# Compressed interaction network in three layers: two accumulator banks for layer 1, a stacked product for two chunks, and another order on ScalarE

## The chip, the cores and the metric

One core of one Trainium2 chip runs the whole program. The metric is the device time of one execution in microseconds, lower being better; the time before is the median of three runs. Engines are named as in the profile: PE (TensorE matmul), PEld (its weight load), DVE (VectorE), ACT (ScalarE), POOL (GpSimd), SP (SyncE, which here only issues DMAs).

## The reference

```python
for i, (W, b) in enumerate(zip(Ws, bs)):          # x: 512 samples, 32 fields, 32 dims
    z = jnp.einsum('bhd,bmd,ohm->bod', h, x, W.reshape(O, H, F))
    z = jax.nn.relu(z + b[None, :, None])
    if i < n_layers - 1:
        half = O // 2
        h, direct = (z[:, :half, :], z[:, half:, :])
    else:
        direct = z
    directs.append(direct)
out = jnp.sum(jnp.concatenate(directs, axis=1), axis=-1)
```

There are three layers, with 128, 128 and 1 outputs. Each forms all products of a hidden row (32 fields in layer 0, 64 hidden rows after) with a field, contracts them with the weights, adds a bias and takes the ReLU. Half of the 128 outputs goes on as hidden rows; the other half (the direct outputs) is summed over the 32 dims.

## The kernel before, in words

The 512 x 32 columns (sample, dim) are cut into 32 **chunks** of 512 columns. For a chunk, products stand on partitions: a tile is 128 products by 512 columns, and a **granule** is four tiles. Granule (i, 0) is layer 0 of chunk i + 1; granules (i, 1) to (i, 4) are layer 1 of chunk i, two with the hidden rows in one arrangement (`h1[:, 0]`) and two in the other (`h1[:, 1]`). Layer 0 has one more, smaller tile, the **stack** (field m with field m + 16): 32 rows, written three times one under another so that one matmul gives its three partial products. Layer 2 is eight small matmuls for two chunks, into `u`.

A tile is contracted in one of two ways. A **whole** tile is one fp32 matmul, two records of PE in the trace. A **split** tile is first cut into a high and a low part in fp32r and takes three matmuls of one record each: high by high weights, high by low weights, low by high weights (L257, L258, L270). ACT makes the high part (`hi`, L515, one instruction for all split tiles of a granule), POOL the low part (`lo`, L505). `SPLIT` says how many tiles of each granule are split: 3, 2, 3, 2, 3. In granule 3 one more is split without POOL: DVE writes its product into a PSUM bank (`prod_d`, L378), ACT makes `hi_d` of it (L520), DVE `lo_d` (L385).

All five engines run lists of instructions in order, written out by hand, and wait on semaphores. A granule goes through them thus:

- DVE multiplies (L372), into one of five places of a ring (`prod`); the place must have been left by PE's granule five earlier (L370). Fields come from `xn` (near rotations, ring of three) or `xf` (far ones, ring of two); in layer 0 the other factor is a copy of the fields in PSUM (`fields4`, L569, made by ACT).
- ACT makes `hi`, POOL makes `lo`, PE contracts (function `contract`, L246).
- ACT takes the results out of the accumulators: `leave_hidden0(i, 0)` (two instructions, L535) and `leave_hidden0(i, 1)` (four, L540) write the hidden rows `h1` of chunk i; `leave_direct0(i)` (L546) the direct rows; `leave_hidden1` (L556) and `leave_direct1` (L561) the same for layer 1.

There is one accumulator for layer 0 (`acc0`) and one for layer 1 (`acc1`). So PE may start layer 0 of the next chunk only when `leave_hidden0(i, 1)` and `leave_direct0(i)` are done (L327, L328), and layer 1 of chunk i only when `leave_direct1(i - 1)` is (L337 to L340).

The order on **ACT** for chunk i (L579 to L598) is: hidden0 (i, 0), hi (i, 0), hidden0 (i, 1), stack's high part (L524), direct0 (i), hi (i, 1), hi (i, 2), copy of the fields of chunk i + 2, hi (i, 3) with hi_d, hidden1 and direct1 of chunk i - 1, hi (i, 4).

The order on **DVE** for chunk i (L446 to L474) is: product (i, 0), stack product (L450), products (i, 1) and (i, 2), stack's low part (L419), and in odd chunks here the sum of the direct rows of two chunks, then products (i, 3) with prod_d, (i, 4), lo_d, and in odd chunks layer 2's small steps (L433, L435). The sum waits for the direct rows of this very chunk:

```python
if i % 2 and j == 2:
    dve.wait_ge(direct0_ready, i + 1)
    if i > 1:
        dve.wait_ge(direct1_ready, i - 1)
    sum_direct(i // 2, slice(0, P) if i > 1 else slice(0, HALF))
```

SP issues the loads, each behind a wait for the products that read the place last (L227 to L239).

Of the kernel before, what the change touches and what calls it, by code (L numbers as in the profile page):

```python
# [5 lines left out]
F32 = mybir.dt.float32  # L6
# [5 lines left out]
P = 128  # L12
# [11 lines left out]
T0 = GROUP + 1  # L24
T1 = 2 * ROT
X4, NEAR, STACK = 0, 1, 1 + GROUP
NEAR_TILES = STACK + 1
# [9 lines left out]
OPENING_SPLIT = ((0, 0, 2, 2, 2), (3, 2, 2, 2, 3))  # L37

CLOSING_SPLIT = (0, 3, 3, 3, 3)
# [4 lines left out]
DVE_GRANULE = 3  # L44
DVE_TILES = 1
LEAVE1_AFTER = RING - 2
# [3 lines left out]
def dve_split(i, j):  # L50
    return DVE_TILES if i and j == DVE_GRANULE else 0

# [6 lines left out]
def cin_kernel(nc, x_near, x_far, x_cols, w0_straight, w0_mirrored, b0, w1, b1, w2, b2, ident, pick_b, out):  # L59
# [18 lines left out]
    with ExitStack() as ctx:  # L78
# [33 lines left out]
        hi_d = sb("hi_d", [P, DVE_TILES, CHUNK], F32R)  # L112
        lo_d = sb("lo_d", [P, DVE_TILES, CHUNK], F32R)
        stack = sb("stack", [3 * FIELDS, CHUNK], F32R)
# [16 lines left out]
        prod_d = psum("prod_d", [P, DVE_TILES, CHUNK])  # L131

        w0_loaded = [sem(f"w0_loaded{part}") for part in range(2)]
# [7 lines left out]
        xf_loaded = [sem(f"xf_loaded{place}") for place in range(XF_RING)]  # L141
        xt_loaded = [sem(f"xt_loaded{place}") for place in range(2)]
        w0_summed = sem("w0_summed")
        w_hi_ready = sem("w_hi_ready")
        w_lo_ready = sem("w_lo_ready")
# [6 lines left out]
        lo_d_ready = sem("lo_d_ready")  # L152
        stack_prod_ready = sem("stack_prod_ready")
# [27 lines left out]
        def _(sp):  # L181
# [23 lines left out]


            load_near_part(0, 0, NEAR + 1, opening_loaded[0])
            load_w0(0, slice(0, 1))
            load_w0(1, slice(1, T0))
            load_near_part(0, NEAR + 1, NEAR + 3, opening_loaded[1])  # L210
            load_near_part(0, NEAR + 3, NEAR_TILES, xn_loaded[0])
            sp.dma_start(b0s[:, :], b0).then_inc(b0_loaded, 16)
            load_near_part(1, 0, NEAR + 1, opening_loaded[2])
            load_near_part(1, NEAR + 1, NEAR_TILES, xn_loaded[1])
            load_w1(0)
# [6 lines left out]
            load_far(1)  # L222
            load_xt(0)
# [3 lines left out]
            for i in range(chunks):  # L227
                if i + XN_RING <= last:
                    sp.wait_ge(prod_ready, number(i, 3) + 1)
                    if i:  # L230
                        sp.wait_ge(prod_d_ready, i)
# [13 lines left out]
        def _(pe):  # L245
            def contract(i, j, acc, w, w_hi, w_lo, closes):  # L246
# [12 lines left out]
                if parts_d:  # L259
                    pe.wait_ge(hi_d_ready, i)  # L260
                    for t in range(parts_d):
                        pe.matmul(acc[:, :], w_hi[whole + t], hi_d[:, t, :], start=False, stop=False)  # L262
                        pe.matmul(acc[:, :], w_lo[whole + t], hi_d[:, t, :], start=False, stop=False)  # L263
                    pe.wait_ge(lo_d_ready, i)
                    for t in range(parts_d):
                        pe.matmul(acc[:, :], w_hi[whole + t], lo_d[:, t, :], start=False, stop=False)  # L266
# [18 lines left out]
            def opening(i, acc):  # L285

                for t in range(GROUP):
                    if i == 0 and t < 2:
                        pe.wait_ge(w0_summed, t + 1)
# [5 lines left out]
                pe.wait_ge(stack_prod_ready, i + 1)  # L295
                pe.matmul(acc[:, :], w0a[0:FIELDS, GROUP, :], first_stack[:, :], start=False,  # L296
# [12 lines left out]
            def turn(half, summed):  # L309
                pe.wait_ge(direct_summed, summed)  # L310
                rows = slice(half * HALF, (half + 1) * HALF)
                for r in range(4):
                    start = half * B_PAIR + r
                    mm = pe.transpose(acc1[:, (half * 4 + r) * HALF:(half * 4 + r + 1) * HALF], sums[rows, start:start + samples - 3:4],
# [5 lines left out]
            for i in range(chunks):  # L320
# [3 lines left out]
                elif i < last:  # L324
# [4 lines left out]
                    if i == 1:  # L329
                        pe.wait_ge(w_lo_ready, 2)  # L330
# [4 lines left out]
                if i == last:  # L335

                    pe.wait_ge(h1_ready, 6 * chunks)  # L337
                    pe.wait_ge(direct0_ready, chunks)
                elif i:

                    pe.wait_ge(h2_ready, i)
                    pe.wait_ge(direct1_ready, i)
                for j in range(1, GRANULES):
                    if i == 0 and j in (1, 3):
                        pe.wait_ge(w1_loaded[j // 2], 16)
                    if i == 0 and j in (2, 3):

                        pe.wait_ge(w_lo_ready, j + 1)
                    layer1(i, j, acc0 if i == last else acc1)
# [4 lines left out]
                    if i == last and j == 2:  # L354

                        pe.wait_ge(h2_ready, i)
                        pe.wait_ge(direct1_ready, i)
# [6 lines left out]
            pe.matmul(fields4[:, 0:4], z2[:, :], pick_bs[:, :], start=True, stop=True).then_inc(z2_final, 1)  # L364

        @block.vector
        def _(dve):
# [7 lines left out]
            def multiply_d(i, fields, by):  # L375
                if i > 1:
                    dve.wait_ge(lo_d_ready, i - 1)
                dve.tensor_tensor(prod_d[:, :, :], fields[:, GROUP - DVE_TILES:, :],  # L378
                                  by.unsqueeze(1).broadcast_to([P, DVE_TILES, CHUNK]), ALU.mult).then_inc(prod_d_ready, 1)

            def make_lo_d(i):
                dve.wait_ge(hi_d_ready, i)
                if i > 1:
                    dve.wait_ge(granule_done, number(i - 1, DVE_GRANULE) + 1)
                dve.tensor_tensor(lo_d[:, :, :], prod_d[:, :, :], hi_d[:, :, :].bitcast(F32),  # L385
                                  ALU.subtract).then_inc(lo_d_ready, 1)

            def layer0(n, i):
                dve.wait_ge(xn_loaded[i % XN_RING], near_loads(i))
                dve.wait_ge(fields4_ready, i - 1)  # L390
                multiply(n, xn[:, i % XN_RING, NEAR:NEAR + GROUP, :], fields4[:, :])
# [5 lines left out]
            def opening(i):  # L397

                for t in range(GROUP):
                    if t == 0:  # L400
                        dve.wait_ge(opening_loaded[2 * i], 16)
                    elif i == 0 and t < GROUP - 1:
# [5 lines left out]
                    if i == 0 and t == 0:  # L408
                        sum_w0(1, slice(1, T0))
                if i:  # L410

                    dve.wait_ge(granule_done, 1)
                dve.tensor_tensor(first_stack[:, :], xn[0:FIELDS, i, STACK, :], xn[0:FIELDS, i, X4, :],
                                  ALU.mult).then_inc(stack_prod_ready, 1)

            def make_stack_lo(i):
                dve.wait_ge(stack_hi_ready, i)
                rows = slice(2 * FIELDS, 3 * FIELDS)
                dve.tensor_tensor(stack[rows, :], spare[rows, :], stack[rows, :].bitcast(F32),  # L419
# [19 lines left out]
            opening(0)  # L439
            mid = slice(FIELDS, 2 * FIELDS)  # L440
            dve.wait_ge(w_hi_ready, 1)
            dve.tensor_tensor(w0_hi[mid, GROUP, :], w0a[mid, GROUP, :], w0_hi[mid, GROUP, :].bitcast(F32),
                              ALU.subtract).then_inc(w_lo_ready, 1)
# [220 lines left out]
```

## Time and profile before

| | |
|---|---|
| time, median of 3 runs | 525.14 us (524.86 to 525.51) |
| the profiled execution | 525.03 us, span 523.1 us |
| busy share of the span | PE 97%, POOL 92%, DVE 88%, ACT 85%, PEld 66% |
| chain that ended last | PE 95%, all else 1% or less each |
| HBM read | 87.79 MB, DMA engines 43.6% busy |

The span runs from the first to the last instruction on the core; 1.9 us of the execution lie around it. An engine's busy share counts its compute instructions alone. The chain is followed back from the last instruction, at each step to what released it, so 95% for PE says that for nearly the whole span nothing but the matmuls ahead held back the next one.

### The profile page before, as it was taken

Reading aid. Unit: us, or ns where it says so; the run is one execution under the profiler, and the core shown is the slowest. Engines: PE = TensorE matmul, PEld = TensorE weight load, DVE = VectorE, ACT = ScalarE, POOL = GpSimd, SP = SyncE. Lnnn points to the kernel's source line nnn. Section 1 sums busy time; section 2 is a strip of 40 time slices with the busy share of each in tenths; the row PEclk is TensorE's granted clock in tenths of the full one; section 3 lists DMA queues with packets and bytes.
Section 4 is the critical chain, followed back from the end, with each engine's and each line's share of the span. In section 5 each row is a group of like instructions: output and inputs, shape, how many; then the busy total and the mean of one; then the engine's idle time right before and its main releaser. Section 6 shows DMA issues by size and latency. Waiting matters only on the chain.

```text
span 523.1 us, 5439 instructions
## 1 busy us (share of the span) xinstructions
PE 508.2 (97%) x1890; PEld 346.3 (66%) x1890; DVE 459.2 (88%) x346; ACT 446.1 (85%) x542; POOL 479.0 (92%) x164
## 2 busy tenths in 40 slices
PE   3989999999999999999999999999999999999996
PEld 1356766767667676766767676677666767676674
DVE  4899898989989899998989999999898989999762
ACT  1789989898998989889898998989899898998951
POOL 0399999999999999999999999999999999999991
PEclk9999999999999999999999999999999999999999
DMA  7945555342555424455433455534355542442000
GB/s 268 415 198 202 202 212 200 138 165 111 208 202 210 184 96 158 177 211 202 171 154 107 192 202 211 200 112 159 143 211 202 203 165 91 178 187 91 0 1 20
DMA packets 13850, 88.40 MB, mean 169 GB/s; under 512 B 2176, under 2 KB 4608, under 8 KB 5760
## 3 DMA queue, kind: packets, MB, share of 16 engines
q1 hardware_dynamic: 13824, 88.06, 43.6%
q8 instruction: 15, 0.25, 0.2%
q14 instruction: 11, 0.09, 0.1%
HBM read 87.79 MB, written 0.26 MB: 168 GB/s over the span
## 4 chain that ended last, share of the span: by engine, by line
PE 95%; ACT 1%; DMA 1%; issue 1%; DVE 1%; POOL 0%; SPq 0%; DVEq 0%; ACTq 0%
PE acc L252 31%; PE acc L270 18%; PE acc L257 18%; PE acc L258 18%; PE u L305 3%; PE acc L266 1%; PE acc L263 1%; PE acc L262 1%; PE acc L333 1%; DMA xn<-in_x_near 1%; PE acc L294 1%; ACT h L540 0%; POOL w_lo L499 0%; DVE prod L406 0%; ACT h L535 0%
## 5 line engine op out<-in xcount | busy, mean ns | idle before, releaser
L505 POOL TENSOR_TENSOR lo<-prod,hi 128x1536 fp32r<-128x1536 f32 (+1 forms) x157 | 473.2, 3062 | 12.7 <-ACT hi L515 12.7
L515 ACT ACTIVATE hi<-prod 128x1536 fp32r<-128x1536 f32 (+1 forms) x157 | 202.7, 1309 | 38.1 <-DVE prod L372 35.9
L257 PE MATMUL acc<-hi,w_hi 128*128 128x512 f32 x407 | 222.9, 548 | 0.0
L372 DVE TENSOR_TENSOR prod<-xf,h 128x2048 f32<-128x2048 f32 x64 | 146.3, 2286 | 24.7 <-PE acc L270 22.4
L252 PE MATMUL acc<-prod,w1s 128*128 128x512 f32 x328 | 162.6, 595 | 2.2 <-issue 1.3
L258 PE MATMUL acc<-hi,w_lo 128*128 128x512 f32 x407 | 160.3, 394 | 0.0
L372 DVE TENSOR_TENSOR prod<-xn,h 128x2048 f32<-128x2048 f32 x64 | 129.7, 2026 | 7.1 <-PE acc L270 3.9
L270 PE MATMUL acc<-lo,w_hi 128*128 128x512 f32 x407 | 120.3, 395 | 0.0
L257 PEld LDWEIGHTS acc<-hi,w_hi 128*128 128x128 f32 x407 | 76.7, 189 | 48.3 <-issue 35.5
L258 PEld LDWEIGHTS acc<-hi,w_lo 128*128 128x128 f32 x407 | 76.7, 189 | 48.1 <-issue 37.4
L270 PEld LDWEIGHTS acc<-lo,w_hi 128*128 128x128 f32 x407 | 77.0, 189 | 18.5
L540 ACT ACTIVATE h<-acc,b0s 32x512 f32<-32x512 f32 x124 | 80.0, 645 | 3.1
L252 PEld LDWEIGHTS acc<-prod,w1s 128*128 128x128 f32 x328 | 60.4, 189 | 31.8 <-issue 20.3
L372 DVE TENSOR_TENSOR prod<-xn,fields 128x2048 f32<-128x2048 f32 x30 | 68.5, 2283 | 3.7 <-PE acc L333 3.6
L535 ACT ACTIVATE h<-acc,b0s 64x512 f32<-64x512 f32 x62 | 40.4, 651 | 8.8 <-PE acc L296 7.3
L252 PE MATMUL acc<-prod,w0a 128*128 128x512 f32 x60 | 30.6, 591 | 0.0
L556 ACT ACTIVATE h<-acc,b1s 64x512 f32<-64x512 f32 (+1 forms) x33 | 21.9, 666 | 7.9 <-PE acc L270 7.5
L385 DVE TENSOR_TENSOR lo_d<-prod_d,hi_d 128x512 fp32r<-128x512 f32 x31 | 21.2, 685 | 2.0 <-ACT hi_d L520 1.9
L561 ACT ACTIVATE direct<-acc,b1s 64x512 f32<-64x512 f32 x31 | 21.3, 686 | 0.9 <-DVE sums L424 0.2
L546 ACT ACTIVATE direct<-acc,b0s 64x512 f32<-64x512 f32 x31 | 21.3, 688 | 0.8
L424 DVE TENSOR_REDUCE sums<-direct 128x32 f32<-128x1024 f32 (+2 forms) x18 | 20.9, 1160 | 1.2 <-ACT direct L561 0.7
L419 DVE TENSOR_TENSOR stack<-spare,stack 32x512 fp32r<-32x512 f32 x30 | 20.6, 688 | 0.9
(51 smaller groups left out, 270.4 us busy)
## 6 DMA issues: line engine op xcount, KB each, us to landing
xn<-in_x_near SPq DMA_DIRECT2D x30, 1536.0 KB, 6.4
xf<-in_x_far SPq DMA_DIRECT2D x32, 1024.0 KB, 6.7
xn<-in_x_near SPq DMA_DIRECT2D x4, 512.0 KB, 5.8
xt<-in_x_cols SPq DMA_DIRECT2D x16, 128.0 KB, 6.1
xn<-in_x_near SPq DMA_DIRECT2D x1, 1024.0 KB, 9.5
w1s<-in_w SPq DMA_DIRECT2D x2, 512.0 KB, 10.7
out<-w0b_res SPq DMA_DIRECT2D x1, 258.0 KB, 2.8
w0a<-in_w_straight SPq DMA_DIRECT2D x1, 256.0 KB, 3.8
```

The source lines that it names most:

```text
L252: mm = pe.matmul(acc[:, :], w[t], prod[:, place, t, :], start=closes[0] and t == parts, stop=closes[1] and not parts and t == GROUP - 1)
L257: pe.matmul(acc[:, :], w_hi[t], hi[:, place, t, :], start=False, stop=False)
L258: pe.matmul(acc[:, :], w_lo[t], hi[:, place, t, :], start=False, stop=False)
L270: mm = pe.matmul(acc[:, :], w_hi[t], lo[:, place, t, :], start=False, stop=closes[1] and t == parts - 1)
L372: dve.tensor_tensor(prod[:, n % RING, 0:whole, :], fields[:, 0:whole, :], by.unsqueeze(1).broadcast_to([P, whole, CHUNK]), ALU.mult).then_ ...
L505: pool.tensor_tensor(lo[:, place, some, :], prod[:, place, some, :], hi[:, place, some, :].bitcast(F32), ALU.subtract).then_inc(lo_ready, 1)
L515: act.activation(hi[:, n % RING, some, :], prod[:, n % RING, some, :], ACT.Copy).then_inc(hi_ready, 1)
L535: act.activation(h1[half * HALF:(half + 1) * HALF, 0, :], acc[0:HALF, :], ACT.Relu, bias=b0s[0:HALF, :]).then_inc(h1_ready, 1)
L540: act.activation(h1[q * FIELDS:(q + 1) * FIELDS, 1, :], acc[of, :], ACT.Relu, bias=b0s[of, :]).then_inc(h1_ready, 1)
L546: act.activation(direct[0:HALF, i % 2 * CHUNK:(i % 2 + 1) * CHUNK], u[HALF:P, :] if i == 1 else acc0[HALF:P, :], ACT.Relu, bias=b0s[HALF:P ...
L556: act.activation(h2[i % 2 * HALF:(i % 2 + 1) * HALF, some], acc[0:HALF, some], ACT.Relu, bias=b1s[0:HALF, :]).then_inc(h2_ready, 1)
L561: act.activation(direct[HALF:P, i % 2 * CHUNK:(i % 2 + 1) * CHUNK], acc1[HALF:P, :], ACT.Relu, bias=b1s[HALF:P, :]).then_inc(direct1_ready, 1)
```

## The change

- **Banks.** Layer 1 has two accumulators, used by turns, so that PE waits for the outputs of chunk i - 2 and no longer of i - 1. The bank is won by joining two: the copy of the fields and the stack product share one (`shared`).
- **Stack.** One stack product serves two chunks (16 rows of each, by three copies), with two weight tiles that pick the chunk. Its operands come by a load of their own (`x_pair`, 384 KB for two chunks), and the near load of a chunk falls from six tiles (1536 KB) to five (1280 KB). ACT copies one operand into `shared` (`copy_pair`), DVE multiplies there in place, ACT makes the high part, DVE the low part: in odd chunks only.
- **Split by DVE.** Granule 1 too has one tile whose low part DVE makes (`DVE_GRANULES`), so one whole tile fewer a chunk.
- **ACT's order** for chunk i becomes: hidden0 (i, 0), hi (i, 0), copy_pair (odd), hi (i, 1) with hi_d, stack's high part (odd), hidden0 (i, 1), hi (i, 2), direct0 (i), hi (i, 3) with hi_d, copy of the fields of chunk i + 2, hi (i, 4), hidden1 and direct1 of chunk i - 1.
- **Opening and closing.** The first loads are cut in other pieces, the low parts of layer 1's weights are made in quarters, one tile more of chunk 0 is split, one fewer of the last.

```diff
-OPENING_SPLIT = ((0, 0, 2, 2, 2), (3, 2, 2, 2, 3))
-CLOSING_SPLIT = (0, 3, 3, 3, 3)
+OPENING_SPLIT = ((0, 1, 2, 2, 2), (3, 2, 2, 2, 3))
+CLOSING_SPLIT = (0, 2, 3, 3, 3)
-DVE_GRANULE = 3
-DVE_TILES = 1
-LEAVE1_AFTER = RING - 2
+DVE_GRANULES = (1, 3)
...
 def dve_split(i, j):
-    return DVE_TILES if i and j == DVE_GRANULE else 0
+    return int(i > 0 and j in DVE_GRANULES)
...
-        acc1 = psum("acc1", [P, CHUNK])
-        fields4 = psum("fields4", [P, CHUNK])
-        spare = psum("spare", [P, CHUNK])
+        acc1 = [psum(f"acc1{place}", [P, CHUNK]) for place in range(2)]
+        shared = psum("shared", [P, CHUNK])
...
+                if i % 2 and (i + 3) // 2 < pairs:
+                    sp.wait_ge(stack_prod_ready, (i + 3) // 2)
+                    load_pair((i + 3) // 2, slice(0, STACKED))
...
-                    pe.wait_ge(stack_lo_ready, i)
-                    pe.matmul(acc0[:, :], w0_hi[0:3 * FIELDS, GROUP, :], stack[:, :], start=False,
+                    pe.wait_ge(stack_lo_ready, (i + 1) // 2)
+                    pe.matmul(acc0[:, :], w0_hi[0:STACKED, GROUP + (i + 1) % 2, :], stack[:, :], start=False,
                               stop=True).then_inc(granule_done, 1)
...
-                elif i:
-                    pe.wait_ge(h2_ready, i)
-                    pe.wait_ge(direct1_ready, i)
+                if i > 1:
+                    pe.wait_ge(h2_ready, i - 1)
+                    pe.wait_ge(direct1_ready, i - 1)
...
+            def make_stack_product(p):
+                dve.wait_ge(pair_ready, p)
+                dve.wait_ge(xp_loaded, 16 * (p + 1))
+                dve.tensor_tensor(shared[0:STACKED, :], shared[0:STACKED, :], xp[:, 1, :],
                                   ALU.mult).then_inc(stack_prod_ready, 1)
...
                 if 0 < i < last:
                     layer0(number(i, 0), i + 1)
-                    rows = slice(0, 3 * FIELDS)
-                    dve.tensor_tensor(spare[rows, :], xn[rows, (i + 1) % XN_RING, STACK, :], fields4[rows, :],
-                                      ALU.mult).then_inc(stack_prod_ready, 1)
                 for j in range(1, GRANULES):
...
                     if dve_split(i, j):
-                        multiply_d(i, fields, h1[:, which, :])
-                    if i and j == DVE_GRANULE + 1:
-                        make_lo_d(i)
-                    if 0 < i < last and j == 2:
-                        make_stack_lo(i)
+                        multiply_d(i, j, fields, h1[:, which, :])
+                    if i % 2 and i < last and j == 1:
+                        make_stack_product((i + 1) // 2)
+                    if i % 2 and i < last and j == 2:
+                        make_stack_lo((i + 1) // 2)
+                    if i and j - 1 in DVE_GRANULES:
+                        make_lo_d(i, j - 1)
                     if i % 2 and j == 2:
                         dve.wait_ge(direct0_ready, i + 1)
...
+            def copy_pair(p):
+                act.wait_ge(xp_loaded, 16 * (p + 1))
+                act.wait_ge(prod_ready, number(2 * p - 1, 0) + 1)
+                act.activation(shared[0:STACKED, :], xp[:, 0, :], ACT.Copy).then_inc(pair_ready, 1)
...
             for i in range(chunks):
                 leave_hidden0(i, 0)
                 if 0 < i < last:
                     make_hi(i, 0)
+                if i % 2 and i < last:
+                    copy_pair((i + 1) // 2)
+                if i:
+                    make_hi(i, 1)
+                else:
+                    w1_hi_half(0)
+                if i % 2 and i < last:
+                    make_stack_hi((i + 1) // 2)
                 leave_hidden0(i, 1)
-                if 0 < i < last:
-                    make_stack_hi(i)
+                if i == 0:
+                    make_hi(i, 1)
+                    w1_hi_half(1)
+                make_hi(i, 2)
                 leave_direct0(i)
-                if i == 0:
-                    w1_hi_half(0)
-                    w1_hi_half(1)
-                for j in range(1, GRANULES):
-                    if j == min(i, LEAVE1_AFTER + 1) and i:
-                        if i == 1:
-                            act.wait_ge(small_loaded, 16 * 3)
-                        leave_hidden1(i - 1, acc1)
-                        leave_direct1(i - 1)
-                    make_hi(i, j)
-                    if j == 2 and i + 2 <= last:
-                        copy_fields(i + 2)
+                make_hi(i, 3)
+                if i + 2 <= last:
+                    copy_fields(i + 2)
+                make_hi(i, 4)
+                if i:
+                    if i == 1:
+                        act.wait_ge(small_loaded, 16 * 3)
+                    leave_hidden1(i - 1, acc1[(i - 1) % 2])
+                    leave_direct1(i - 1, acc1[(i - 1) % 2])
```

## Rows read from the trace of the kernel before

**Rows 1.** The page: busy time of each engine

```profile
PE 508.2 (97%) x1890; PEld 346.3 (66%) x1890; DVE 459.2 (88%) x346; ACT 446.1 (85%) x542; POOL 479.0 (92%) x164
```

**Rows 2.** Stretches: start:end, length, busy of PE, PEld, DVE, ACT, POOL; clock

```profile
254.21:285.38 31.17, 31.17 (x120) 21.64 (x119) 28.58 (x22) 28.08 (x35) 30.23 (x11) 1.00 0.44 173
285.38:316.55 31.17, 31.17 (x119) 21.64 (x118) 28.68 (x22) 28.07 (x35) 30.09 (x11) 1.00 0.45 173
```

**Rows 3.** Timeline of PE (start, length): first matmuls of granules 1 to 4

```profile
257.38 1.88 PE L252 MATMUL acc<-prod,w1s 128*128 128x512 f32 x4
...
260.50 1.02 PE L252 MATMUL acc<-prod,w1s 128*128 128x512 f32 x2
...
263.44 1.02 PE L252 MATMUL acc<-prod,w1s 128*128 128x512 f32 x2
...
266.39 1.02 PE L252 MATMUL acc<-prod,w1s 128*128 128x512 f32 x2
```

**Rows 4.** Timeline of ACT: end of an even chunk, then an odd chunk

```profile
269.91 0.60 ACT L520 ACTIVATE hi_d<-prod_d 128x512 fp32r<-128x512 f32 x1
270.53 0.69 ACT L556 ACTIVATE h<-acc,b1s 64x512 f32<-64x512 f32 x1
271.24 0.69 ACT L561 ACTIVATE direct<-acc,b1s 64x512 f32<-64x512 f32 x1
271.95 1.49 ACT L515 ACTIVATE hi<-prod 128x1536 fp32r<-128x1536 f32 x1
273.47 1.33 ACT L535 ACTIVATE h<-acc,b0s 64x512 f32<-64x512 f32 x2
275.14 1.49 ACT L515 ACTIVATE hi<-prod 128x1536 fp32r<-128x1536 f32 x1 [0.35 <-DVE prod L372]
276.65 2.66 ACT L540 ACTIVATE h<-acc,b0s 32x512 f32<-32x512 f32 x4
279.25 0.58 ACT L524 ACTIVATE stack<-spare 96x512 fp32r<-96x512 f32 x1
279.86 0.69 ACT L546 ACTIVATE direct<-acc,b0s 64x512 f32<-64x512 f32 x1
280.57 2.44 ACT L515 ACTIVATE hi<-prod 128x1024 fp32r<-128x1024 f32 x2
283.03 0.60 ACT L569 ACTIVATE fields<-xn 128x512 f32<-128x512 f32 x1
284.95 1.06 ACT L515 ACTIVATE hi<-prod 128x1024 fp32r<-128x1024 f32 x1 [1.33 <-DVE prod L372]
```

**Rows 5.** Timeline of DVE: the same odd chunk, from product (i, 2) on

```profile
278.88 2.29 DVE L372 TENSOR_TENSOR prod<-xf,h 128x2048 f32<-128x2048 f32 x1 [0.66 <-PE acc L270]
281.20 0.69 DVE L419 TENSOR_TENSOR stack<-spare,stack 32x512 fp32r<-32x512 f32 x1
281.92 1.22 DVE L424 TENSOR_REDUCE sums<-direct 128x32 f32<-128x1024 f32 x1
283.17 1.75 DVE L372 TENSOR_TENSOR prod<-xn,h 128x1536 f32<-128x1536 f32 x1
...
285.67 2.29 DVE L372 TENSOR_TENSOR prod<-xf,h 128x2048 f32<-128x2048 f32 x1
```

**Rows 6.** Timeline of PE: the one stop for layer 1's outputs

```profile
85.41 1.96 PE L252 MATMUL acc<-prod,w1s 128*128 128x512 f32 x4 [0.76 <-ACT h L556]
```

**Rows 7.** Stretch with a gap of PE in chunk 0 (columns of rows 2)

```profile
20.00:34.83 14.83, 13.37 (x40) 7.14 (x40) 14.72 (x9) 12.49 (x16) 13.46 (x6) 1.00 0.85 343
```

**Rows 8.** Timeline of PE: the matmul behind that gap

```profile
28.53 1.96 PE L252 MATMUL acc<-prod,w1s 128*128 128x512 f32 x4 [1.34 <-issue]
```

**Rows 9.** Timeline of ACT: hidden0 of chunks 1 and 2

```profile
27.85 1.32 ACT L535 ACTIVATE h<-u,b0s 64x512 f32<-64x512 f32 x2
...
45.33 2.66 ACT L540 ACTIVATE h<-acc,b0s 32x512 f32<-32x512 f32 x4
```

**Rows 10.** Timeline of ACT: first step behind the last granule

```profile
516.25 0.83 ACT L556 ACTIVATE h<-acc,b1s 64x256 f32<-64x256 f32 x2 [5.55 <-PE acc L270]
```

More of the change, by code:

```diff
@@ L259, in contract @@
                 if parts_d:
[L260 to L266, printed above, removed]
+                    d, at = dve_number(i, j), dve_place(j)
+                    pe.wait_ge(hi_d_ready, d)
+                    pe.matmul(acc[:, :], w_hi[whole], hi_d[:, at, :], start=False, stop=False)
+                    pe.matmul(acc[:, :], w_lo[whole], hi_d[:, at, :], start=False, stop=False)
+                    pe.wait_ge(lo_d_ready, d)
+                    pe.matmul(acc[:, :], w_hi[whole], lo_d[:, at, :], start=False, stop=False)
                 if parts:
@@ L313, in turn @@
                     start = half * B_PAIR + r
-                    mm = pe.transpose(acc1[:, (half * 4 + r) * HALF:(half * 4 + r + 1) * HALF], sums[rows, start:start + samples - 3:4],
+                    mm = pe.transpose(acc0[:, (half * 4 + r) * HALF:(half * 4 + r + 1) * HALF], sums[rows, start:start + samples - 3:4],
                                       idents[rows, rows])
@@ L345, in _ @@
                         pe.wait_ge(w1_loaded[j // 2], 16)
-                    if i == 0 and j in (2, 3):
-                        pe.wait_ge(w_lo_ready, j + 1)
-                    layer1(i, j, acc0 if i == last else acc1)
+                    if i == 0:
+                        pe.wait_ge(w1_lo_ready, j)
+                    layer1(i, j, acc1[i % 2])
                     if j == U_AFTER and i and i % 2 == 0:
@@ L363, in _ @@
             pe.wait_ge(z2_ready, 1)
-            pe.matmul(fields4[:, 0:4], z2[:, :], pick_bs[:, :], start=True, stop=True).then_inc(z2_final, 1)
+            pe.matmul(shared[:, 0:4], z2[:, :], pick_bs[:, :], start=True, stop=True).then_inc(z2_final, 1)
         @block.vector
@@ L408, in opening, with make_stack_lo @@
                     if i == 0 and t == 0:
[L409 to L413, printed above, removed]
+                        sum_w0(1, slice(1, 3))
+                    if i == 0 and t == 2:
+                        sum_w0(2, slice(3, T0))
+            def make_stack_product(p):
+                dve.wait_ge(pair_ready, p)
+                dve.wait_ge(xp_loaded, 16 * (p + 1))
+                dve.tensor_tensor(shared[0:STACKED, :], shared[0:STACKED, :], xp[:, 1, :],
                                   ALU.mult).then_inc(stack_prod_ready, 1)
[L416 to L419, printed above, removed]
+            def make_stack_lo(p):
+                dve.wait_ge(stack_hi_ready, p)
+                rows = slice(2 * FIELDS, STACKED)
+                dve.tensor_tensor(stack[rows, :], shared[rows, :], stack[rows, :].bitcast(F32),
                                   ALU.subtract).then_inc(stack_lo_ready, 1)
@@ L478, in _ @@
             dve.wait_ge(granule_done, number(last, 4) + 1)
-            dve.tensor_scalar(direct[HALF:P, CHUNK:PAIR], acc0[HALF:P, :], b1s[HALF:P, :], 0.0,
+            dve.tensor_scalar(direct[HALF:P, CHUNK:PAIR], acc1[last % 2][HALF:P, :], b1s[HALF:P, :], 0.0,
                               ALU.add, ALU.max).then_inc(direct1_ready, 1)
@@ L620 @@
     rotated = [(lane + 4 * t + quadrant) % fields for t in range(ROT)]
-    near = np.stack([lane] + rotated[:GROUP] + [(lane + fields // 2) % fields], axis=1)
+    near = np.stack([lane] + rotated[:GROUP], axis=1)
     far = np.stack(rotated[GROUP:], axis=1)
@@ L624 @@
     x_far = np.ascontiguousarray(chunked[:, far]).reshape(-1, GROUP * CHUNK)
+    half = fields // 2
+    both = chunked.reshape(-1, 2, 2, half, CHUNK).transpose(0, 3, 2, 1, 4)
+    both = both.transpose(0, 3, 1, 2, 4).reshape(-1, fields, 2 * CHUNK)
+    x_pair = np.ascontiguousarray(np.tile(both, (1, 3, 1))).reshape(-1, 2 * CHUNK)
     w0 = np.asarray(L0_rec_W0).reshape(P, fields, fields)
@@ L628 @@
     mirrored = np.zeros((P, T0, P), w0.dtype)
-    for s in range(17):
-        m = np.arange(fields if s < 16 else fields // 2)
-        for copy in range(3 if s == 16 else 1):
-            rows = (s % 4 + copy) * fields + m
-            straight[rows, s // 4] = w0[:, m, (m + s) % fields].T
-            if s:
-                mirrored[rows, s // 4] = w0[:, (m + s) % fields, m].T
+    for s in range(16):
+        m = np.arange(fields)
+        rows = s % 4 * fields + m
+        straight[rows, s // 4] = w0[:, m, (m + s) % fields].T
+        if s:
+            mirrored[rows, s // 4] = w0[:, (m + s) % fields, m].T
+    m = np.arange(half)
+    for chunk in range(2):
+        for copy in range(3):
+            rows = copy * fields + chunk * half + m
+            straight[rows, GROUP + chunk] = w0[:, m, m + half].T
+            mirrored[rows, GROUP + chunk] = w0[:, m + half, m].T
     w1_all = np.asarray(L0_rec_W1).reshape(P, HALF, fields)
     w1 = np.zeros((P, T1, P), w1_all.dtype)
-    for j, (which, half) in enumerate(LAYER1):
+    for j, (which, far_tiles) in enumerate(LAYER1):
         for t in range(GROUP):
             h = lane + fields * ((quadrant + which) % 2)
-            w1[:, j * GROUP + t] = w1_all[:, h, rotated[half * GROUP + t]].T
+            w1[:, j * GROUP + t] = w1_all[:, h, rotated[far_tiles * GROUP + t]].T
     w2 = np.zeros((2, HALF, 2, fields), np.asarray(L0_rec_W2).dtype)
```

141 lines of the change are left out of this document (81 added, 60 removed).

## The prediction, made before the changed kernel was run

> **What bounds the kernel now.** I read the page's busy times first: PE is busy 97% of the span [rows 1]. Then two pairs of chunks in the middle, cut at the start of layer 0 of every second chunk: each takes 31.17 us, PE is busy in all of it, and the second repeats the first [rows 2]. So in the steady part the matmuls alone set the pace. ACT is busy 28.1, DVE 28.6 and POOL 30.1 to 30.2 us of the 31.17 [rows 2]. The timelines then show how the others follow. ACT goes from step to step with gaps of 0.02 us, except where it waits for a product: 0.35 us before the high part (i, 0) and 1.33 us before (i, 3) in this odd chunk [rows 4]. The second wait is the one to keep in mind. In odd chunks DVE puts the sum of the direct rows (281.92) between product (i, 2) and product (i, 3), so the latter starts 1.25 us after the sum, ends at 284.92, and ACT starts 0.03 us later [rows 4, 5]. That costs nothing now, as PE is far behind; and the sum itself waits for nothing, because ACT made direct0 at 279.86, while DVE was still at product (i, 2), which ended at 281.17 [rows 4, 5].
>
> **The change part by part.** All is costed against the profiled execution: span 523.1 and 1.9 around it, 525.0, which is 0.1 under the median of the runs.
>
> *Matmuls.* Granule 1 has two whole tiles and takes 3.12 us (257.38 to 260.50); granule 3, with one whole, two split and one split by DVE, takes 2.95 (263.44 to 266.39) [rows 3]. After the change granule 1 has the form of granule 3: 0.17 us less, in 31 chunks 5.3 us, and 30.83 for a pair. The stack's matmuls stay as many.
>
> *Second bank.* PE no longer waits for hidden1 and direct1 of the chunk just before. The trace has one such stop, 0.76 us [rows 6]. Gain at most 0.8 us, and only where PE is the bound.
>
> *Loads.* For two chunks 2 x 1280 + 384 = 2944 KB instead of 3072, and one more issue on SP. Its new wait, for the stack product, stands behind waits for later products of the same chunk, so it holds up nothing: the near and far loads behind it go as before. Zero.
>
> *ACT's work.* I price each step by its start to the next start [rows 4]: three-tile high part 1.52, hidden0 1.35 (two) and 2.60 (four), direct0, hidden1, direct1 0.71 each, two-tile high part 1.08 (1.06 and the gap), hi_d 0.62, stack 0.61, fields 0.62. The new copy_pair has no row; it lies between the stack's high part (0.58) and the copy of the fields (0.60), of which I take the latter, as it too goes from SBUF to PSUM: 0.62. A chunk is then 14.66 us (hi_d now twice), a pair 29.32 + 0.62 + 0.61 for copy_pair and stack = 30.55, just under PE's 30.83. With no waits ACT would still keep up.
>
> *ACT's order.* This decides. direct0 (i) moves behind hi (i, 2), and hi (i, 3) comes next on ACT. DVE's wait for direct0 (i) in odd chunks stays where it is: in front of the sum, with product (i, 3) queued behind the sum on DVE. So in every odd chunk a loop closes that no buffer loosens: ACT direct0 (i), DVE sum, DVE product (i, 3), ACT hi (i, 3). Between two neighbouring steps of ACT lie 1.25 for the sum (281.92 to 283.17), 1.75 for the product [rows 5] and three handovers, of which the one from DVE to ACT shows 0.03 [rows 4, 5]; less the 0.02 gap, ACT stands idle 3.04 us. DVE has nothing else to do in it: its low parts of the stack and of granule 1 are behind it by then. The idle time cannot be made up by running ahead, since both ends of it are steps of ACT.
>
> Three smaller waits follow from the same order, as hidden1 and direct1 no longer stand before hi (i, 4). Product (i, 4) starts 2.50 us after product (i, 3) and takes 2.29 [rows 5], so it ends 4.82 after that start; ACT meanwhile has hi (1.75 after it), hi_d and fields, 2.32, and waits 0.72 in the odd chunk. In the even chunk product (i, 3) starts with the end of hidden0 (i, 1), and ACT has hi (i, 2) and direct0 besides: it waits 0.29. And hi (i, 1) of an even chunk needs product (i, 1), which starts with the end of hidden0 (i, 0): 1.75 + 0.05 against 1.52 for hi (i, 0), a wait of 0.27; in an odd chunk copy_pair covers it.
>
> *Sum of a pair.* 30.55 + 3.04 + 0.72 + 0.29 + 0.27 = 34.87 us on ACT, against 31.17 now. PE (30.83), POOL (30.2) and DVE (28.6 less one stack product and one low part, plus two of each kind for granule 1, some 30) fit into that. PE now waits for direct0 before layer 0. direct0 of an even and of the next odd chunk end 16.2 us apart, and of the odd and the next even one 18.7; PE's two halves are 15.8 (with layer 2) and 15.0, so it waits about 0.3 and 3.7 us.
>
> What PE's clock makes of a wait of 3.7 us is not in the trace. The nearest row is a gap of 1.34 us in chunk 0 [rows 8]; in the stretch around it PE has 13.37 busy of 14.83 us and the granted clock is 1.00, the upper level [rows 7]. I take no loss; the upper bound is the last rival. The Trainium skill, page "TensorE: Matmul & The Clock Gate", section "Why this matters for your kernels", speaks against the change here: it asks for short gaps between bursts of matmuls, as the clock otherwise returns to its lower level. By the rows the sum stays 34.87 for a pair; by that rule it would be the last rival's.
>
> *Opening.* ACT starts hidden0 of chunk 1 at 27.85 now [rows 9], right behind the last high part of chunk 0. The steps of ACT before that are nearly the same, as are the loads in front of them, so I keep 27.85, within 2 us. From there by the prices above: chunk 1 is an odd chunk with a two-tile (i, 2), 19.2 us with its waits, and chunk 2 up to the end of hidden0 (2, 1) another 7.45: 54.5, where the trace of before has 47.9 (45.33 + 2.60) [rows 9].
>
> *The rest.* 14 pairs of 34.87 from chunk 2 to chunk 30: 488.2. Then PE sets the end: 2.3 to direct0 (30), some 28 for the nine granules left (30.83 less one layer 0), and the tail, which from the last matmul to the end of the span is 7.1 (6.85 from the row, 0.25 before it) [rows 10]: 37.4. Together 54.5 + 488.2 + 37.4 = 580.1, and 1.9 around it: **582 us**.
>
> **The rivals.**
>
> *PE stays the bound (faster).* If direct0 (i) were done before DVE comes to the sum, nothing of the loop would show: 525.0 - 5.3 - 0.8 = 519 us. For it speaks that the sum waits for nothing today, and that ACT without waits (30.55) fits under PE. The place where it is decided is the order of hi (i, 2) and direct0 (i): hi (i, 2) cannot start before product (i, 2) ends, so direct0 cannot end before 2.2 us after it, and DVE has only two short steps until then, low parts of 0.7 each (as 281.20) [rows 5]. It would need the wait to be for an earlier chunk, and the code asks for `i + 1`. 4%.
>
> *Only the large wait counts.* The three smaller ones sum to 1.28 and depend on a few tenths each: on steps that overlap, and on how early DVE starts. Without them a pair is 33.6, and the whole 582 - 15 x 1.28 = 563 us. The overlaps in rows 4 (two high parts in 2.46 where I count 2.60) speak a little for it. 9%.
>
> *The clock falls in PE's wait.* If each wait of 3.7 us put the clock at its lower level through the next layer 0, that granule would take twice its 3.2 us and the next chunk's product (i, 1), which waits for the granule behind it, would come about 2.4 us late: 14 x 2.4 more, 616 us. For it: the gap is longer than any that the trace shows between granules. Against it: it is one gap in 35 us, and PE has time to spare in the other half. 7%.
>
> **How the numbers follow.** The forecast has 79%; no change that can be measured, 1%, would need gains and losses to cancel. The range goes down to 556, which takes in the second rival with its prices 0.4 us less for a pair, and up to 606, which is 1 us more for a pair and ten of the 14 gaps of the third rival at half their price. A difference of about 0.2% is what a measurement of this kernel can tell. Faster has the first rival's 4%, same 1%, slower 95%.
>
> **What the profile would show.** Right: pairs of 34.9 us; in every odd chunk ACT idle about 3.0 us before a two-tile high part, released by DVE's product, and DVE idle about 2.5 us before the sum, released by ACT's direct0; PE's busy time about 30.8 for a pair, with its long wait before layer 0 of the next even chunk; granule 1 at 2.95. Wrong: a pair near 30.9 with PE always busy (first rival); ACT's waits for products near 3 us a pair and no more (second); weight loads and matmuls twice as long after PE's wait and a granted clock under 1 in the middle (third). It fails as a whole if ACT has that idle time and PE none.

## The result, and the profile after the change

The changed kernel takes 572.62 us (median of four, 570.63 to 574.16), against 525.33 for the kernel before in the same runs: ratio 1.0898 [1.0854, 1.0943], slower (in brackets, here and below, the 95% interval). The forecast was 582, its range 556 to 606. The profiled execution took 570.63 us, with a span of 568.8.

The page: busy time of each engine, and in the second line the granted clock in 40 slices (compare [rows 1]).

```profile
PE 517.4 (91%) x1921; PEld 356.2 (63%) x1921; DVE 457.3 (80%) x378; ACT 463.2 (81%) x574; POOL 481.8 (85%) x167
...
PEclk9997999989999899998999989998999989999898
```

No engine is busy for more than 91% of the span, and ACT, which will turn out to set the pace, for only 81%. Stretches of the kernel after, two neighbouring pairs, cut as in [rows 2] and with its columns:

```profile
259.33:293.96 34.63, 32.48 (x121) 22.66 (x121) 28.43 (x24) 29.19 (x37) 30.39 (x11) 0.96 0.42 152
293.96:327.63 33.67, 31.09 (x121) 21.95 (x121) 28.34 (x24) 29.14 (x37) 30.37 (x11) 0.99 0.42 156
```

A pair takes 34.63 or 33.66 us, by turns, against 31.17 before. The view of the waits says who waits for whom (us in total, times, longest):

```profile
ACT hi L543 <- DVE prod L392: 73.0, 80, 2.9
...
DVE sums L449 <- ACT direct L583: 34.6, 16, 3.0
```

ACT waits for products, and DVE for direct rows before its sum: the two halves of a loop. Timeline of ACT, end of an even chunk and an odd one (compare [rows 4]):

```profile
296.36 1.49 ACT L543 ACTIVATE hi<-prod 128x1536 fp32r<-128x1536 f32 x1 [0.17 <-DVE prod L392]
...
302.15 0.60 ACT L554 ACTIVATE shared<-xp 96x512 f32<-96x512 f32 x1
302.69 1.04 ACT L543 ACTIVATE hi<-prod 128x1024 fp32r<-128x1024 f32 x1
303.64 0.57 ACT L548 ACTIVATE hi_d<-prod_d 128x512 fp32r<-128x512 f32 x1
304.12 0.58 ACT L561 ACTIVATE stack<-shared 96x512 fp32r<-96x512 f32 x1
304.73 2.65 ACT L577 ACTIVATE h<-acc,b0s 32x512 f32<-32x512 f32 x4
307.32 1.47 ACT L543 ACTIVATE hi<-prod 128x1536 fp32r<-128x1536 f32 x1
308.82 0.69 ACT L583 ACTIVATE direct<-acc,b0s 64x512 f32<-64x512 f32 x1
312.45 1.06 ACT L543 ACTIVATE hi<-prod 128x1024 fp32r<-128x1024 f32 x1 [2.95 <-DVE prod L392]
...
315.25 1.49 ACT L543 ACTIVATE hi<-prod 128x1536 fp32r<-128x1536 f32 x1 [0.49 <-DVE prod L392]
...
321.19 1.06 ACT L543 ACTIVATE hi<-prod 128x1024 fp32r<-128x1024 f32 x1 [0.31 <-DVE prod L392]
```

Timeline of DVE in the same odd chunk (compare [rows 5]):

```profile
303.52 2.27 DVE L392 TENSOR_TENSOR prod<-xf,h 128x2048 f32<-128x2048 f32 x1
305.82 0.69 DVE L444 TENSOR_TENSOR stack<-shared,stack 32x512 fp32r<-32x512 f32 x1
306.54 0.69 DVE L406 TENSOR_TENSOR lo_d<-prod_d,hi_d 128x512 fp32r<-128x512 f32 x1
309.54 1.22 DVE L449 TENSOR_REDUCE sums<-direct 128x32 f32<-128x1024 f32 x1 [2.30 <-ACT direct L583]
310.67 1.75 DVE L392 TENSOR_TENSOR prod<-xn,h 128x1536 f32<-128x1536 f32 x1
```

Read the two across: direct0 ends on ACT at 309.51, the sum starts at 309.54, product (i, 3) at 310.67 and ends at 312.42, and ACT goes on at 312.45. For 2.95 us ACT stands idle for work that it set off itself, and for 2.30 us before that DVE stood idle. Before the change direct0 came ahead of hi (i, 2), and the sum waited for nothing.

PE's timeline at the start of layer 0 in the two pairs:

```profile
259.33 2.04 PE L278 MATMUL acc<-prod,w0a 128*128 128x512 f32 x2 [2.57 <-issue]
260.38 1.42 PE L283 MATMUL acc<-hi,w_hi 128*128 128x512 f32 x1
...
263.99 1.02 PE L278 MATMUL acc<-prod,w1s 128*128 128x512 f32 x2
...
293.96 1.10 PE L278 MATMUL acc<-prod,w0a 128*128 128x512 f32 x2 [2.15 <-issue]
294.49 0.80 PE L283 MATMUL acc<-hi,w_hi 128*128 128x512 f32 x1
...
297.23 1.02 PE L278 MATMUL acc<-prod,w1s 128*128 128x512 f32 x2
...
300.18 1.02 PE L278 MATMUL acc<-prod,w1s 128*128 128x512 f32 x2
```

Behind a stop of 2.57 us the first matmuls take twice as long, the lower level of the clock, and layer 0 lasts 4.66 us (259.33 to 263.99); behind 2.15 it lasts 3.27 (293.96 to 297.23). Granule 1 has become 2.95 us, as forecast. The delay reaches ACT through DVE's next product, which waits for PE: its high part waits 0.62 us, where the undisturbed pair shows no wait, and the one after it 0.30 (ACT's timeline):

```profile
266.61 1.49 ACT L543 ACTIVATE hi<-prod 128x1536 fp32r<-128x1536 f32 x1 [0.62 <-DVE prod L392]
...
269.02 1.06 ACT L543 ACTIVATE hi<-prod 128x1024 fp32r<-128x1024 f32 x1 [0.30 <-DVE prod L392]
```

The pair with the lower clock thus costs 0.97 us more, and as PE is later in it by its longer layer 0, its next stop is only 2.15 and the clock stays up. That fits the alternation, but the length of the stop alone does not settle whether the clock falls, as the last section shows.

### The profile page after: what moved, and what is told of

It is laid out like the page before. It is cut to its first block, busy times and chain, and to the rows that moved or that the text cites. A ratio compares the mean times of both kernels' runs of the same rounds, so it can differ in the third digit from the quotient of the medians.

```text
span 568.8 us, 5692 instructions
## 1 busy us (share of the span) xinstructions
PE 517.4 (91%) x1921; PEld 356.2 (63%) x1921; DVE 457.3 (80%) x378; ACT 463.2 (81%) x574; POOL 481.8 (85%) x167
## 4 chain that ended last, share of the span: by engine, by line
PE 80%; issue 7%; ACT 7%; DVE 2%; DVEq 0%; ACTq 0%
PE acc L278 23%; PE acc L283 15%; PE acc L284 15%; PE acc L295 15%; ACT h L577 4%; PE acc L289 2%; PE acc L291 2%; PE acc L288 2%; PE u L330 2%; DVE prod L392 1%; PE acc L358 1%; ACT hi_d L548 1%; ACT hi L543 1%; ACT h L572 0%; ACT h L593 0%
## 5 line engine op out<-in xcount | busy, mean ns | idle before, releaser
L533 POOL TENSOR_TENSOR lo<-prod,hi 128x1536 fp32r<-128x1536 f32 (+2 forms) x158 | 475.6, 3032 | 62.1 <-ACT hi L543 60.8
L543 ACT ACTIVATE hi<-prod 128x1536 fp32r<-128x1536 f32 (+2 forms) x158 | 205.7, 1302 | 73.9 <-DVE prod L392 73.0
L392 DVE TENSOR_TENSOR prod<-xn,h 128x1536 f32<-128x1536 f32 (+1 forms) x64 | 113.2, 1768 | 37.8 <-ACT h L572 19.8
L278 PE MATMUL acc<-prod,w1s 128*128 128x512 f32 x266 | 135.8, 596 | 0.6 <-issue 0.6
L392 DVE TENSOR_TENSOR prod<-xn,shared 128x2048 f32<-128x2048 f32 x30 | 68.5, 2282 | 18.1 <-PE acc L358 18.1
L278 PEld LDWEIGHTS acc<-prod,w1s 128*128 128x128 f32 x266 | 49.0, 189 | 14.2 <-issue 4.6
L406 DVE TENSOR_TENSOR lo_d<-prod_d,hi_d 128x512 fp32r<-128x512 f32 x62 | 42.5, 686 | 0.5
L400 DVE TENSOR_TENSOR prod_d<-xn,h 128x512 f32<-128x512 f32 x62 | 42.7, 689 | 0.0
L278 PEld LDWEIGHTS acc<-prod,w0a 128*128 128x128 f32 x60 | 11.7, 221 | 46.4 <-issue 45.1
L548 ACT ACTIVATE hi_d<-prod_d 128x512 fp32r<-128x512 f32 x62 | 36.5, 588 | 0.8
```

The costliest lines, as they stand in the source:

```text
L278: mm = pe.matmul(acc[:, :], w[t], prod[:, place, t, :], start=closes[0] and t == parts, stop=closes[1] and not parts and t == GROUP - 1)
L392: dve.tensor_tensor(prod[:, n % RING, 0:whole, :], fields[:, 0:whole, :], by.unsqueeze(1).broadcast_to([P, whole, CHUNK]), ALU.mult).then_ ...
L400: dve.tensor_tensor(prod_d[:, :], fields[:, GROUP - 1, :], by, ALU.mult).then_inc(prod_d_ready, 1)
L406: dve.tensor_tensor(lo_d[:, dve_place(j), :], prod_d[:, :], hi_d[:, dve_place(j), :].bitcast(F32), ALU.subtract).then_inc(lo_d_ready, 1)
L533: pool.tensor_tensor(lo[:, place, some, :], prod[:, place, some, :], hi[:, place, some, :].bitcast(F32), ALU.subtract).then_inc(lo_ready, 1)
L543: act.activation(hi[:, n % RING, some, :], prod[:, n % RING, some, :], ACT.Copy).then_inc(hi_ready, 1)
```

## Experiments

Theory: the loop direct0 (i), sum, product (i, 3), hi (i, 3) takes the time, and ACT, with some 29.7 us of work and its own waits, is the pace of a pair. Rivals: that ACT has too much work (the second hi_d), that PE's clock takes it, or that the new bank, stack or split cost by themselves. The first four kernels ran beside a kernel before of 524.91, the next four beside 525.09, the last beside 525.50.

**The sum goes behind product (i, 4).**

```diff
-                    if i % 2 and j == 2:
+                    if i % 2 and j == GRANULES - 1:
```

> The sum of the direct rows, with its wait for direct0 (i), goes behind product (i, 4) on DVE; all else stays as changed. Theory (the loop direct0, sum, product (i, 3), high part (i, 3) is the cost): ACT's wait of 2.95 us before the high part (i, 3) of odd chunks goes, and the one of 0.5 before the high part (i, 4) falls to some 0.2 as in even chunks; ACT then needs 29.7 + 0.8 = 30.5 us for a pair, PE's 30.8 becomes the bound, PE has no long wait left and its clock stays at the upper level: 516 to 524 us. Rival 1 (ACT has too much work in any order, since it makes two hi_d in each chunk): 33 us for a pair stay, with the wait in another place, 560 to 573. Rival 2 (the falling clock is the main cost): only the second pairs get faster, 565.

Measured: 531.05 us, 1.0116 [1.0095, 1.0138]. The large wait is gone and with it 41.6 us, but 516 to 524 is missed: a pair takes 31.39 us. Its timeline, from product (i, 4) of an odd chunk to layer 0 behind the next even one:

```profile
291.11 2.29 DVE L392 TENSOR_TENSOR prod<-xf,h 128x2048 f32<-128x2048 f32 x1 [0.45 <-PE acc L295]
...
293.92 1.21 DVE L449 TENSOR_REDUCE sums<-direct 128x32 f32<-128x1024 f32 x1
...
295.83 2.28 DVE L392 TENSOR_TENSOR prod<-xn,shared 128x2048 f32<-128x2048 f32 x1
...
305.46 0.68 ACT L583 ACTIVATE direct<-acc,b0s 64x512 f32<-64x512 f32 x1
306.25 1.10 PE L278 MATMUL acc<-prod,w0a 128*128 128x512 f32 x2 [0.30 <-issue]
```

Product (i, 4) waits for PE to leave a place of the ring, the sum and layer 2's steps stand behind it on DVE, the next chunk's product (0) behind these, and that chunk's direct0, still behind hi (i, 2) on ACT, ends at 306.14, when PE already waits for it. By this timeline a second loop, through PE, has taken the place of the first, 0.56 us a pair over PE's 30.83.

**direct0 goes ahead of hi (i, 2), the sum stays.**

```diff
-                make_hi(i, 2)
                 leave_direct0(i)
+                make_hi(i, 2)
```

> direct0 (i) goes ahead of the high part (i, 2) on ACT, nothing else is touched. Theory (loop): the sum starts 1.5 us sooner, one three-tile high part, so ACT's wait of 2.95 us before the high part (i, 3) of odd chunks falls to about 1.5, a pair of 33.66 takes 32.2, and PE's wait gets so much shorter that the clock stays up: 14 x (34.15 - 32.2) less, 543 us, within 4. Rival 1 (ACT's work): a step moved within ACT's list changes nothing, 568 to 575. Rival 2 (clock alone): 565.

Measured: 541.32, 1.0305 [1.0283, 1.0326], as expected. Pairs are 32.26, and the loop is shorter, not gone:

```profile
329.81 1.06 ACT L543 ACTIVATE hi<-prod 128x1024 fp32r<-128x1024 f32 x1 [1.44 <-DVE prod L392]
```

PE stops for about 1.15 us a pair, and the clock falls in none of the 13 stops after the opening (a stop of 2.23 us in the opening did bring it down). Two steps of ACT exchanged are worth 31.3 us, the falls of the clock that go away among them.

**Only granule 3 is split by DVE.**

```diff
-DVE_GRANULES = (1, 3)
+DVE_GRANULES = (3,)
```

> Only granule 3 has a tile whose low part DVE makes, as before the change; banks, stack and order stay as changed. Theory (ACT sets the pace, PE waits): PE gets 0.34 us more for a pair and yet the time falls, because ACT makes two hi_d less (1.2 us); of that some 0.7 is given back, since product (i, 1) has four tiles again and ends 0.5 us later: 33.2 us for a pair, clock up: 14 x (34.15 - 33.2) = 13 less, 557 us, within 5. Rival (matmuls still set the pace): 5 us more, 576.

Measured: 572.43, 1.091 [1.0877, 1.0943]: neither number. ACT does have less to do, but waits as much longer (its timeline; the second row is an even chunk):

```profile
348.59 1.06 ACT L543 ACTIVATE hi<-prod 128x1024 fp32r<-128x1024 f32 x1 [3.07 <-DVE prod L392]
...
357.86 1.06 ACT L543 ACTIVATE hi<-prod 128x1024 fp32r<-128x1024 f32 x1 [0.84 <-DVE prod L392]
358.95 2.65 ACT L577 ACTIVATE h<-acc,b0s 32x512 f32<-32x512 f32 x4
```

Before hi (i, 1) of an even chunk it waits 0.84 instead of 0.31, as product (i, 1) is one instruction of four tiles again and ends 0.53 us later; in an odd chunk 0.22 is new, and the large wait is 3.07 instead of 2.95. These 0.87 us eat up nearly all that the two hi_d took (0.48 and 0.47, start to start), and most pairs without a fall of the clock stay at 33.64. The work of the second split isn't what the change costs.

**PE is kept busy in its stop** by four matmuls into an unused part of a bank; nothing else changes.

```diff
+                    if i % 2 == 0 and i > 2:
+                        pe.wait_ge(v_ready, i // 2 - 1)
+                        for _ in range(4):
+                            pe.matmul(u[:, 256:512], w1s[:, 0, :], w1s[:, 0:2, :].rearrange("p t o -> p (t o)"),
+                                      start=True, stop=True)
```

> Four matmuls of 256 columns, fp32, into a part of the layer 2 bank that nothing reads, stand on PE ahead of its wait before layer 0 in even chunks from 4 on; they take about 1.7 of the 2.2 to 2.6 us that PE stands there. Theory (the clock falls in every second of these waits and costs 1.0 us each time): all pairs take 33.66, granted clock 1.00 through the middle, 7 x 0.98 = 7 us less, 564 to 566 for 571 to 574. Rival (the slower matmuls lie in ACT's shadow, the alternation has another cause): no change, 571 to 574, with pairs of 33.7 and 34.6 by turns.

Measured: 565.29, 1.0763 [1.074, 1.0786], as expected. All pairs after the opening are 33.66, and layer 0 starts at the upper level in each of them:

```profile
256.34 1.89 PE L354 MATMUL u<-w1s 128*128 128x256 f32 x8
259.09 1.10 PE L278 MATMUL acc<-prod,w0a 128*128 128x512 f32 x2 [0.86 <-issue]
```

So the falls of the clock after the opening take 572.62 - 565.29 = 7.3 us; the other 40 stay. The fall in the opening, behind a stop of 5.9 us, is there in both runs.

**Both edits at once,** the sum behind product (i, 4) and direct0 ahead of hi (i, 2).

```diff
-                    if i % 2 and j == 2:
+                    if i % 2 and j == GRANULES - 1:
...
-                make_hi(i, 2)
                 leave_direct0(i)
+                make_hi(i, 2)
```

> The sum behind product (i, 4) on DVE, and direct0 (i) ahead of the high part (i, 2) on ACT. Theory (what is left in the run with the sum alone moved, 31.4 us for a pair, is PE's wait of 0.3 us for direct0 before layer 0 of even chunks, at the end of the chain product (i, 4), sum, product (i + 1, 0), high parts, direct0): direct0 comes 1.5 us sooner, PE never waits in the steady part, a pair takes PE's 30.8 to 30.9; with 2 to 3 us won where PE stood at 52 us: 518 to 523 us, under the 525 of before. Rival (ACT or DVE is full and only shifts its waits): 31.3 for a pair, 527 to 530.

Measured: 519.47 (519.37 to 520.13), 0.9894 [0.9878, 0.9911]: faster than both kernels. PE is busy again in the whole of a pair, and at 94% the chain is PE's:

```profile
300.00:330.84 30.84, 30.84 (x122) 21.91 (x121) 28.15 (x24) 29.06 (x37) 30.25 (x11) 1.00 0.46 171
```

The banks, the shared stack, the second split and the new opening and closing, with this order, are worth 5.6 us together (no run takes them apart); the places of the sum and direct0 alone cost the other 53.

**The sum goes behind product (i, 3), ahead of (i, 4),** with direct0 ahead of hi (i, 2); `late_sum_mid` is the run just above.

```diff
-                    if i % 2 and j == 2:
+                    if i % 2 and j == 3:
...
-                make_hi(i, 2)
                 leave_direct0(i)
+                make_hi(i, 2)
```

> As late_sum_mid, but the sum behind product (i, 3) and prod_d, ahead of product (i, 4). Theory: the sum fills 0.45 us in which DVE waits for PE there and delays product (i, 4) by 0.6 to 0.7; the high part (i, 4) waits for it on ACT, but nothing of it reaches PE: 518 to 524 us, within 2 us of late_sum_mid. Rival (any sum between two products of an odd chunk costs its 1.2 us): 14 x 0.6 more than late_sum_mid.

Measured: 529.91, 1.0098 [1.0079, 1.0118]; 518 to 524 is missed, and the rival's 14 x 0.6 us more, some 528, is nearer. The sum now waits for nothing, but delays product (i, 4), and ACT waits for that (DVE, then ACT):

```profile
289.37 1.21 DVE L449 TENSOR_REDUCE sums<-direct 128x32 f32<-128x1024 f32 x1
290.50 2.28 DVE L392 TENSOR_TENSOR prod<-xf,h 128x2048 f32<-128x2048 f32 x1
...
292.81 1.49 ACT L543 ACTIVATE hi<-prod 128x1536 fp32r<-128x1536 f32 x1 [1.32 <-DVE prod L392]
```

A pair of 31.55 is ACT's work of 29.73 and waits of 1.32, 0.31 and 0.19. The slack that I had counted on, PE's 30.83 less 29.73, is 1.1 us; the waits together are 1.82, and the 0.72 beyond the slack is what the pair is over PE's 30.83.

**hidden1 and direct1 go back ahead of hi (i, 4);** the sum and direct0 stay as in the changed kernel.

```diff
-                make_hi(i, 4)
                 if i:
...
                     leave_direct1(i - 1, acc1[(i - 1) % 2])
+                make_hi(i, 4)
```

> The changed kernel with hidden1 and direct1 of chunk i - 1 ahead of the high part (i, 4) again, as before the change; the sum and direct0 stay. Theory (the two small waits are paid by ACT as the large one is): the waits before the high part (i, 4), 0.49 in odd and 0.17 in even chunks, go; 33.0 us for a pair, and the clock stays up as PE stands 0.7 us less: 14 x (34.15 - 33.0) = 16 less, 556 us, within 4. Rival (the large wait alone sets the pace and takes up what is won): 33.66, at most the clock's 7 us less, 565 or more.

Measured: 561.62, 1.0697 [1.0673, 1.0721], over the 556 ± 4. The pairs are 32.99 us, as expected, but PE's stops, now 1.7 to 1.9 us, still bring the clock down in 4 of the 14 after the opening, each time behind a stop of 1.90, at 1.4 each; I had counted on none. The smaller waits are thus worth 0.67 us a pair, and the large one stays.

**The loop in the kernel before:** its direct0 goes behind hi (i, 2), from chunk 3 on, and nothing else of the change is made.

```diff
-                leave_direct0(i)
+                if i < 3:
+                    leave_direct0(i)
...
                     make_hi(i, j)
+                    if j == 2 and i > 2:
+                        leave_direct0(i)
```

> The kernel before the change, with one thing of it alone: direct0 (i) behind the high part (i, 2) on ACT, for chunks from 3 on. Theory (the loop over the sum): the high part (i, 3) of odd chunks starts 1.5 us later; ACT has 28.75 us of work for a pair and then waits 2.4 there, 0.4 before the high part (i, 2) and up to 1 before (i, 0): 31.5 to 32.4 for a pair instead of 31.17, 530 to 543 us. Rival (the late direct0 does harm only with the second hi_d, as ACT has 2.4 us of waits to give): 525, no change.

Measured: 540.34, 1.029 [1.0275, 1.0305], inside 530 to 543. One moved step makes the same signs in a kernel with one bank, its old stack and one split (DVE, then ACT):

```profile
324.06 1.22 DVE L424 TENSOR_REDUCE sums<-direct 128x32 f32<-128x1024 f32 x1 [1.54 <-ACT direct L546]
...
327.10 1.06 ACT L515 ACTIVATE hi<-prod 128x1024 fp32r<-128x1024 f32 x1 [2.44 <-DVE prod L372]
```

**hidden1 and direct1 ahead of hi (i, 4), and the sum behind product (i, 3), with direct0 ahead of hi (i, 2).**

```diff
-                    if i % 2 and j == 2:
+                    if i % 2 and j == 3:
...
-                make_hi(i, 2)
                 leave_direct0(i)
+                make_hi(i, 2)
...
-                make_hi(i, 4)
                 if i:
...
                     leave_direct1(i - 1, acc1[(i - 1) % 2])
+                make_hi(i, 4)
```

> The run with the sum behind product (i, 3) and the early direct0 (31.55 us for a pair), and besides hidden1 and direct1 of chunk i - 1 ahead of the high part (i, 4) on ACT. Reading to be tested: a pair takes the longer of PE's 30.83 and ACT's 29.7 us of work and the waits that its own steps release; with the sum there ACT waits 1.32 before the high part (i, 4) in odd chunks, 0.19 in even ones and 0.31 before (i, 1). With 1.4 us of work put into the first two of these waits they go, ACT needs 30.1, PE is the bound again: 30.83 to 30.9 for a pair, 518 to 521 us. Rival (a sum ahead of product (i, 4) costs its 1.1 us wherever ACT's other steps stand): 31.5, 528 to 531.

Measured: 519.28 (518.99 to 519.67), 0.9886 [0.987, 0.9903], the time as expected. The wait before hi (i, 4) is gone (under 0.1 us): hi (i, 4) is the row at 285.20. A wait of 0.74 comes up further on, before hi (i + 1, 0) at 288.79, whose product stands behind product (i, 4) and layer 2's steps on DVE. With 0.30 before hi (i + 1, 1) the waits are 1.04 us, which fits into the slack of 1.1, and pairs are 30.85 (ACT's timeline):

```profile
285.20 1.49 ACT L543 ACTIVATE hi<-prod 128x1536 fp32r<-128x1536 f32 x1
286.71 1.33 ACT L572 ACTIVATE h<-acc,b0s 64x512 f32<-64x512 f32 x2
288.79 1.49 ACT L543 ACTIVATE hi<-prod 128x1536 fp32r<-128x1536 f32 x1 [0.74 <-DVE prod L392]
```

## Why the prediction was right about the loop, off in two sizes and wrong about the clock

The forecast of 582 us was 11.4 over the profiled execution (9.4 over the median). Point by point:

- **PE, 30.83 a pair: right.** Granule 1 takes 2.95, and with ACT out of the way pairs take 30.84. PE did not set the pace in the changed kernel.
- **The large wait, 3.04: right.** It measured 2.95, with DVE's idle 2.30 before the sum (2.5 forecast). Moved alone into the kernel before, direct0 costs 15 us there; the sum and direct0 put elsewhere in the changed kernel take away 53. This is shown, not argued.
- **The smaller waits, 1.28: a little too large.** In the order of the prediction they measured 0.49 for 0.72, 0.17 for 0.29, and 0.31 for 0.27: 0.97. With the large one, 3.92 instead of 4.32, over 14 pairs 5.6 us less. The second rival's 33.6 us is what an undisturbed pair takes, but not for its reason: the smaller waits are there, and hidden1 and direct1 moved back shorten a pair by 0.67.
- **ACT's work, 30.55: mis-sized, the largest miss of the sum.** A pair at the upper clock is 33.66 with 3.92 of waits, so the work is 29.74: 0.81 less, over 14 pairs 11.3 us. My prices, start to next start, came from one order of steps, and steps overlap more in this one. The rows of the odd chunk above show 0.95 from the two-tile high part of granule 1 to hi_d (I took 1.08), 0.48 from hi_d to the stack's high part (0.62), 0.54 from copy_pair to the next (0.62).
- **"I take no loss" for the clock: wrong.** The last rival's mechanism, which I gave 7%, occurred, though at a smaller price. Layer 0 was 1.4 us longer, not 3.2, as the clock was up again before its end; 0.97 of that reached the pair, not 2.4; and it struck every second pair, where the stop was the longer one. That is 7 x 0.97 = 6.8 us more than forecast in 14 pairs (the first behind the stop of 5.85 us in the opening), and filling the seven later ones gave 7.3 back. PE's stops were 2.57 and 2.15, with none in the other half (3.7 and 0.3 forecast), as the pairs were shorter. The Trainium skill, page "TensorE: Matmul & The Clock Gate", section "Why this matters for your kernels", asks for short gaps between bursts of matmuls, as the clock otherwise returns to its lower level; the trace agrees in direction, with a granted clock of 0.96 in the stretch behind the stop of 2.57 us, though this stop, and those of 1.90 in another run, are shorter than the gaps that the page warns of. The direction of that rule was the better guide here than the row of a gap of 1.34 us [rows 8], from which I took no loss: no row had shown what a longer stop does.
- **Opening and rest.** The end of hidden0 (2, 1) came at 52.1, where I had 54.5. Start to start this is 2.5 less: hidden0 of chunk 1 started at 26.52 instead of 27.85, and chunk 1 took 18.2 instead of 19.2. The stretch from the end of hidden0 (30, 1) to the end took 38.6 instead of 37.4, with one more fall of the clock in it.

In sum -2.5 - 11.3 - 5.6 + 6.8 + 1.2 = -11.4, and the profiled execution is 582 - 570.63 = 11.4 below the forecast. Errors of opposite sign helped each other: with all other terms right and no loss for the clock the forecast would have been 570.6 - 6.8 - 1.2 = 562.6. That the forecast came within 11.4 us is thus in part luck. The upper end of the range was also added up wrongly: 1 us more for each of 14 pairs and ten falls at 1.2 give 608, not 606.

The first rival, PE as the bound at 519 us, fell for the changed kernel; the same 519 is what both mended orders give, so its sum was right for a kernel whose sum does not wait.

Open: the second loop, with the late sum alone, was read from its timeline, and that it goes away with direct0 ahead of hi (i, 2) was shown, but its steps were not varied one by one. What decides whether the clock falls in a stop is not settled either, as the last section shows.

## What to carry to other kernels

Before a step is moved back in one engine's list, follow every list that waits for it and look for a way back to the same engine: a step of A, its consumer on B, what is queued behind that consumer, the next step of A. Buffers don't loosen such a loop, and neither busy share shows it: ACT was 81% busy and set the pace. Count the waits that an engine makes for itself against its slack to the slowest engine (here 1.1 us of a pair of 31): waits of 1.04 together cost nothing, 1.82 showed in the time; and price work by start to start in the order in which it will run, as a sum of prices from another order was 2.7% too high here (30.55 for 29.74 us).

## What was not expected of the hardware

The clock has no sharp edge by the length of PE's stop alone. These are the stops after the opening, by kernel:

- In the changed kernel 2.56 to 2.59 us brought the lower level in all seven such stops, and 2.15 in none of seven.
- With one split, stops of 2.20 to 2.24 did in 4 of 13, at every third or fourth pair, and one of 2.60 did not.
- With hidden1 ahead of hi (i, 4), stops of 1.88 to 1.92 did in 4 of 10, and those of 1.71 to 1.73 in none of four.
- Stops of 1.15 and 0.86 never did.

A fall cost 1.0 to 1.6 us of the pair. What decides between equal stops stays open.
